# One order of work per engine and named PSUM banks, in place of one list and a round robin

**Trace summary.** The page is one execution under the profiler, slowest core; times in us unless marked ns, Lnnn a source line. Parts: engine busy times, 40 slices in busy tenths (PEclk is TensorE's granted clock), DMA queues, the critical chain, the costliest instruction groups (busy, mean ns, idle before and its releaser), DMA issues.

```text
span 190.6 us, 3128 instructions
## 1 busy us (share of the span) xinstructions
PE 179.8 (94%) x1094; PEld 136.8 (72%) x1094; DVE 136.9 (72%) x388; ACT 93.8 (49%) x162; POOL 36.0 (19%) x59
## 2 busy tenths in 40 slices
PE   6949899959989999999999999999999999999993
PEld 5717584426546889889555989887379888989883
DVE  3579997695567899997642999977028968853853
ACT  3237389639856331249868122497562234532220
POOL 4659601960320004402000000500000200000000
PEclk9999999996999999999999999999999999999999
DMA  5996000000000000000100000000100000010001
GB/s 150 255 224 156 2 3 0 0 2 0 5 0 0 0 3 2 0 0 3 55 0 0 3 0 0 2 3 2 55 0 3 0 0 3 0 57 0 3 0 55
DMA packets 11409, 5.00 MB, mean 26 GB/s; under 512 B 4913, under 2 KB 11281, under 8 KB 11393
## 3 DMA queue, kind: packets, MB, share of 16 engines
q1 hardware_dynamic: 10736, 4.24, 9.0%
q10 hardware_dynamic: 656, 0.56, 1.0%
HBM read 3.74 MB, written 1.05 MB: 25 GB/s over the span
## 4 chain that ended last, share of the span: by engine, by line
PE 84%; DVE 10%; ACT 2%; issue 2%; POOL 1%; DVEq 0%
PE bank L706 17%; PE bank L792 10%; PE bank L682 9%; PE bank L684 9%; PE bank L683 9%; PE bank L671 6%; PE bank L775 6%; PE bank L690 4%; PE bank L763 4%; PE bank L713 3%; DVE neg_max L556 3%; DVE xn L485 3%; PE bank L807 2%; ACT q_st L419 1%; PE bank L755 1%
## 5 line engine op out<-in xcount | busy, mean ns | idle before, releaser
L455 ACT ACTIVATE silu<-bank 128x512 f32<-128x512 f32 x36 | 21.5, 598 | 50.0 <-PE bank L684 47.3
L706 PEld LDWEIGHTS bank<-wd_sb,hid 128*128 128x128 f32 x288 | 35.8, 191 | 1.7 <-issue 0.2
L706 PE MATMUL bank<-wd_sb,hid 128*128 128x128 f32 x288 | 36.5, 275 | 0.0
L505 DVE TENSOR_TENSOR hid_u<-bank,silu 128x512 f32<-128x512 f32 (+1 forms) x33 | 22.1, 669 | 13.8 <-PE bank L684 12.6
L556 DVE TENSOR_REDUCE neg_max<-bank 128x4 f32<-128x308 f32 x64 | 26.7, 466 | 7.1 <-PE bank L763 7.1
L428 ACT ACTIVATE probs<-bank 102x512 f32<-102x512 f32 (+1 forms) x48 | 25.6, 608 | 8.8 <-PE bank L775 5.9
L510 DVE TENSOR_TENSOR hid<-bank,hid_u 128x512 f32<-128x512 f32 (+1 forms) x33 | 22.3, 675 | 1.1
L319 POOL TENSOR_SCALAR var_eps<-mean_var 128x4 f32<-128x4 f32 x8 | 1.8, 228 | 103.0 <-DVE mean_var L475 103.0
L775 PE MATMUL bank<-q_st,k_bd 128*102 128x512 f32 (+1 forms) x48 | 17.6, 437 | 0.5 <-ACT q_st L419 0.5
L763 PE MATMUL bank<-k_bd,q_st 128*128 128x308 f32 x64 | 16.4, 323 | 0.2
L682 PE MATMUL bank<-x2t_hi,wg_hi 128*128 128x512 f32 x36 | 16.4, 456 | 0.0
(11 more groups left out here) (110 smaller groups left out, 297.5 us busy)
## 6 DMA issues: line engine op xcount, KB each, us to landing
x_sb<-in_x SPq DMA_DIRECT2D x3, 256.0 KB, 6.1
out_y<-y_sb SPq DMA_DIRECT2D x3, 256.0 KB, 2.3
wg_sb<-in_gate SPq DMA_DIRECT2D x1, 512.0 KB, 4.7
wu_sb<-in_up SPq DMA_DIRECT2D x1, 512.0 KB, 4.5
wd_sb<-in_down SPq DMA_DIRECT2D x1, 512.0 KB, 4.1
out_y<-y_sb SPq DMA_DIRECT2D x2, 128.0 KB, 1.9
wk_sb<-in_wk ACTq DMA_DIRECT2D x1, 224.0 KB, 4.8
v_mask<-in_v_mask SPq DMA_DIRECT2D x1, 192.0 KB, 5.4
```

Of the source, the lines that this page charges most:

```text
L455: nc.scalar.activation(silu[:, u % 2], bank("gate", b, g)[:], ACT.Silu).then_inc(silu_done, 1)
L505: nc.vector.tensor_tensor(hid_u[:, u % 2, tok], bank("up", n, p)[:, tok], silu[:, u % 2, tok], ALU.mult).then_inc(hid_u_done, 1)
L706: ins = nc.tensor.matmul(acc_of(n, t)[:, t * D:(t + 1) * D], hid[:, u % 3, t * P:(t + 1) * P], wd_sb[:, p], start=(p == 0 and first), stop ...
```

**Timings so far.**

- time, median of 3 runs: 194.29 us (192.74 to 194.98)
- profiled execution, its time: 192.42 us
- its span in the profile: 190.6 us
- PE busy: 179.8 us (94%), 1094 matmuls
- VectorE (DVE) busy: 136.9 us (72%), 388 instructions
- ScalarE (ACT) busy: 93.8 us (49%), 162 instructions
- GpSimd (POOL) busy: 36.0 us (19%), 59 instructions
- chain that ended last: PE 84%, DVE 10%, ACT 2%, issue 2%, POOL 1%

**Computes.**

```python
def xattn(x, y):
    q, k, v = x @ wq + bq, y @ wk + bk, y @ wv + bv      # split in 16 heads of 8
    attn = softmax(einsum('bhqd,bhkd->bhqk', q, k) / sqrt(8))
    return einsum('bhqk,bhkd->bhqd', attn, v) @ wo + bo

def ffn(flat):
    topk_scores, topk_idx = top_k(flat @ router_w.T + router_bias, 2)
    combine = zeros((N, 16)).at[arange(N)[:, None], topk_idx].add(softmax(topk_scores))
    hidden = silu(einsum('nd,kde->nke', flat, gate_proj)) * einsum('nd,kde->nke', flat, up_proj)
    out = einsum('nk,nkd->nd', combine, einsum('nke,ked->nkd', hidden, down_proj))
    return out + (silu(flat @ sh_gate.T) * (flat @ sh_up.T)) @ sh_down.T

x = x + xattn(layernorm(x), ctx_768)
x = x + ffn(layernorm(x))
```

**Change tried.** Each engine gets an order of its own, and PE's names the bank (`@`) of every step that fills one; a count of each kind's steps in the engine's own order replaces the batch number in the waits, and every kind of PE step signals on a semaphore of its own in place of one per bank. An expert unit is no longer one step: gate, up, spread, silu, hid_u, hid and down are placed one by one. xt_hi, xt_lo, q_hi, q_lo and neg_max get a second buffer, silu and hid_u a third. x + bo, the second residual and the output are kept in x_sb itself, the gate and up weights are loaded into hid and hid_u ahead of their first use, and x2t and comb_t keep two batches in place of four. x of batch 1 is loaded ahead of v_mask. Adding bo on GpSimd now waits for the batch's norm. The warm-up is 24 matmuls of 256 columns in place of 18 of 512.

The list ORDER of before, in the kernel above, is taken out, as is the round robin. The core of the diff:

```diff
-WARM = 18
 EPS = 1e-5
+WARM = 24
+
+
+
+PE_ORDER = """
+            k2@0 v3@1 xt0@2 k1@3 v2@0 v0@4 k3@3 q0@2 v1@0 k0@5 xt1@1 place_q0@2 place_q0@0
+            place_q0@4 place_q0@2 q1@0 sq0@3 sq0@2 sq0@3 sq0@2 sq0@4 sq0@0 sq0@5 sq0@1 sq0@3 sq0@2
+            sq0@4 sq0@0 sq0@5 sq0@1 sq0@3 sq0@2 place_q1@4 place_q1@0 place_q1@5 sq1@4 place_q1@3
+            sq1@2 sq1@5 max0@5 sq1@2 sq1@3 sq1@4 sq1@0 sq1@1 sq1@2 sq1@3 sq1@4 sq1@0 sq1@1 st0@5
+            st0@2 st0@3 st0@4 st0@5 sq1@0 st0@2 sq1@1 st0@3 sq1@0 st0@4 weigh0@1 st0@4 st0@3 st0@2
+            st0@0 weigh0 xt2@0 weigh0 max1@2 xt3@0 den0@1 q2@3 inv0@1 st1@2 st1@4 st1@5 st1@1 q3@0
+            wo0@4 st1@5 st1@2 st1@1 weigh1@0 st1@1 st1@4 st1@2 st1@5 weigh1 st1@5 x2t0@2 place_q2@4
+            weigh1 sq2@2 gate0@4 router0@5 up0@2 den1@0 gate0@1 place_q2@4 up0@3 place_q2@1 sq2@4
+            gate0@0 inv1@2 up0@4 sq2@3 place_q2@1 gate0@5 down0 up0@1 comb0@5 sq2@2 gate0@4 sq2@3
+            spread0@1 spread0@5 spread0@2 up0@0 sq2@1 sq2@3 spread0@4 down0 sq2@1 gate0@3 sq2@0
+            sq2@5 up0@1 sq2@3 sq2@2 down0 spread0@3 gate0@5 sq2@1 sq2@2 up0@0 sq2@1 sq2@5 spread0@4
+            gate0@2 wo1@0 up0@2 max2@3 spread0@5 gate0@1 down0 up0@0 place_q3@2 spread0@3 st2@4
+            st2@1 down0 st2@2 st2@0 down0 st2@4 st2@1 x2t1@5 st2@2 st2@0 weigh2@3 st2@2 st2@5 st2@0
+            st2@1 gate1@4 weigh2 router1@0 sq3@4 down0 place_q3@5 weigh2 place_q3@4 sq3@0 place_q3@5
+            den2@3 sq3@4 up1@0 sq3@5 sq3@1 gate1@2 inv2@3 sq3@5 sq3@4 down0 sq3@0 sq3@1 sq3@5 down0
+            sq3@3 up1@1 sq3@5 sq3@0 gate1@4 down1 sq3@4 sq3@1 sq3@0 up1@5 wo2@4 gate1@0 comb1@5
+            up1@1 spread1@5 gate1@0 spread1@4 spread1@1 up1@3 max3@0 gate1@5 x2t2@2 down1 spread1@4
+            down1 st3@0 st3@4 st3@1 st3@5 router2@2 down1 st3@0 st3@4 down1 st3@5 st3@2 st3@0
+            weigh3@1 comb2@2 st3@5 st3@4 st3@0 weigh3 up1@0 weigh3 gate1@0 spread1@4 den3@1 up1@5
+            down1 gate1@1 spread1@5 up1@0 inv3@1 gate1@5 down1 up1@5 spread1@1 gate2@0 spread1@4
+            up2@5 down1 gate2@4 down1 up2@4 wo3@5 gate2@0 down2 up2@0 spread2@5 gate2@4 spread2@1
+            up2@0 down2 gate2@4 x2t3@1 up2@0 spread2@4 gate2@5 spread2@2 up2@1 router3@5 gate2@0
+            spread2@2 up2@1 down2 gate2@0 spread2@5 up2@4 down2 gate2@1 spread2@2 up2@3 down2
+            gate3@4 spread2@3 up3@1 down2 gate3@4 down2 up3@4 down2 gate3@1 down2 up3@1 comb3@4
+            gate3@3 down3 up3@3 spread3@4 gate3@1 spread3@2 up3@3 down3 gate3@2 down3 up3@2
+            spread3@3 gate3@1 spread3@4 up3@2 down3 gate3@4 down3 up3@4 spread3@2 gate3@1 spread3@3
+            up3@4 down3 spread3@3 down3 spread3@4 down3*2
+            """
+ACT_ORDER = """
+            ctx_rep2 ctx_rep0 ctx_rep3 ctx_rep1 k2 xt0 k1 k3 q0 k0 xt1 place_q0*4 q1 split_gate0
+            split_up0 place_q1*4 max0 st0*12 xt2 den_copy0 max1 xt3 inv0 st1*3 q3 st1 q2 st1*8 x2t0
+            place_q2 den_copy1 silu0*2 place_q2 gap_exp0 place_q2 silu0 place_q2 silu0 inv1 comb0
+            silu0*4 max2 silu0 place_q3 st2*5 x2t1 st2*6 silu1 st2 place_q3 gap_exp1 den_copy2
+            place_q3*2 silu1 inv2 silu1*2 comb1 silu1 max3 x2t2 silu1 st3*6 gap_exp2 st3*3 comb2
+            st3*3 den_copy3 silu1*2 inv3 silu1 silu2*5 x2t3 silu2*2 gap_exp3 silu2*2 silu3*3 comb3
+            silu3*6
+            """
+DVE_ORDER = """
+            moments0 norm0 split_wq0 k2 moments1 k1 xt0 v2 norm1 v3 q0 v1 v0 xt1 k0 k3 moments2
+            sq0*2 q1 sq0*14 split_router0 sq1*3 place_max0 moments3 sq1*13 place_max1 norm2 norm3
+            xt2 den0 xt3 att0 q3 wo0 q2 midnorm0 x2t0 sq2 route0 den1 hid0 sq2 hid_u0 combine0 sq2
+            hid_u0 att1 hid_u0 sq2*2 hid0*2 sq2*2 hid_u0 sq2 hid0 sq2*4 hid_u0 hid0 sq2*2 hid_u0
+            sq2*2 hid0 place_max2 wo1 hid_u0 hid0 midnorm1 hid_u0 hid0*2 x2t1 route1 sq3 combine1
+            sq3 den2 sq3*3 hid1 sq3*5 store0 sq3*3 hid_u1 att2 sq3*3 hid_u1 wo2 hid_u1 hid1
+            place_max3 midnorm2 hid_u1 hid1*3 x2t2 route2 combine2 hid_u1 hid1 den3 hid_u1 hid1
+            hid_u1 att3 hid_u1 hid1*2 hid2 store1 hid_u2 wo3 hid_u2 hid2 midnorm3 hid2 hid_u2 x2t3
+            hid2 hid_u2 hid2 hid_u2 route3 hid2 hid_u2 combine3 hid2 hid_u2*2 hid2*2 hid3 hid_u3
+            store2 hid_u3*2 hid3*2 hid_u3*2 hid3*2 hid_u3*2 hid3*2 hid_u3 hid3*2 store3
+            """
+POOL_ORDER = """
+            root0 place0 place2 place1 sel0 place3 root1 x_bo0 x_bo1 k_bd0*4 k_bd1*3 split_gate0
+            split_up0 k_bd1 k_bd2*2 root3 k_bd2*2 k_bd3*4 root2 x_bo2 x_bo3 midroot0 midroot1
+            midroot2 midroot3
+            """
...
+def steps(order):
+    seen, plan = {}, []
+    for word in order.split():
+        word, _, bank = word.partition("@")
+        word, _, times = word.partition("*")
+        kind, b = word[:-1], int(word[-1])
+        for _ in range(int(times or 1)):
+            part = seen.get((kind, b), 0)
+            seen[kind, b] = part + 1
+            plan.append((kind, b, part, int(bank) if bank else None))
+    return plan
+
+
+def counts(plan):
+
+    seen, count = {}, {}
+    for kind, b, part, _ in plan:
+        seen[kind] = seen.get(kind, 0) + 1
+        count[kind, b, part] = seen[kind]
+    return count
...
-        q_hi = sb("q_hi", [P, S], F32R)
-        q_lo = sb("q_lo", [P, S], F32R)
+        q_hi = sb("q_hi", [P, 2, S], F32R)
+        q_lo = sb("q_lo", [P, 2, S], F32R)
...
-        xt_hi = sb("xt_hi", [P, S], F32R)
-        xt_lo = sb("xt_lo", [P, S], F32R)
+        xt_hi = sb("xt_hi", [P, 2, S], F32R)
+        xt_lo = sb("xt_lo", [P, 2, S], F32R)
...
-        neg_max = sb("neg_max", [P, T, H])
+        neg_max = sb("neg_max", [P, 2, T, H])
...
+        bank_of, before, last_on = {}, {}, [None] * 6
+        for kind, b, part, k in PE_PLAN:
+            if k is not None:
+                bank_of[kind, b, part] = banks[k]
+                before[kind, b, part] = last_on[k]
+                last_on[k] = kind, b, part
...
+                    pool.wait_ge(ld["bo"], 16)
+                    pool.wait_ge(xn_ready[0], DVE_N["norm", b, 0])
+                    nc.gpsimd.tensor_tensor(x_sb[:, b], x_sb[:, b], bo_sb[:].unsqueeze(1).to_broadcast([P, T, D]),
+                                            ALU.add).then_inc(x_bo_ready, 1)
...
+            for kind, b, part, _ in POOL_PLAN:
+                if kind == "root":
+                    inverse_root(0, b)
+                elif kind == "midroot":
+                    inverse_root(1, b)
...
+                elif kind == "k_bd":
+
+                    g = part
+                    pool.wait_ge(ld["consts"], 16)
+                    pool.wait_ge(k_lo_ready, DVE_N["k", g, 0])
...
+                    act.wait_ge(max_ps, PE_N["max", b, 0])
                     for g in range(G):
                         a = slice(QUAD * g, QUAD * (g + 1))
+                        act.wait_ge(sq_ps, PE_N["sq", b, (T - 1) * G + g])
                         nc.scalar.activation(q_st[a, b % 2, g], bank("max", b, 0)[a, 0:S], ACT.Copy)\
...
-                nc.tensor.matmul(pd[:], warm[:, 0:P], warm[:], start=True, stop=True)
...
+                nc.tensor.matmul(acc[:, 0:2 * P], warm[:, 0:P], warm[:], start=True, stop=True)
```

More of the change, by code:

```diff
@@ L38, in build @@
     NU = NP + 1
+    NPB = 8
+    NS = 3
     SCALE = float(HD) ** -0.5
-    assert D == P and GK == KC[-1][1] and 2 * F == P and HG * HD == QUAD
+    assert D == P and 2 * F == P and HG * HD == QUAD
+    PE_PLAN, ACT_PLAN, DVE_PLAN, POOL_PLAN = (steps(o) for o in (PE_ORDER, ACT_ORDER, DVE_ORDER, POOL_ORDER))
+    PE_N, ACT_N, DVE_N, POOL_N = (counts(p) for p in (PE_PLAN, ACT_PLAN, DVE_PLAN, POOL_PLAN))
     ctx = ExitStack()
@@ L222, in build @@
[L222 to L245, removed]
@@ L265, in build @@
[L265 to L268, removed]
+        zeroed = sem("zeroed")
+        place_ready = sem("place_ready")
+        var_ready = [sem("var1_ready"), sem("var2_ready")]
+        rstd_ready = [sem("rstd1_ready"), sem("rstd2_ready")]
+        k_bd_ready = sem("k_bd_ready")
@@ L457, in _, with moments @@
         @block.vector
         def _(dve):
-            steps = [0]
+            taken = [0]
             def chain(ins):
                 ins.then_inc(dve_step, 1)
-                steps[0] += 1
-                dve.wait_ge(dve_step, steps[0])
-            def moments(which, n, src):
+                taken[0] += 1
+                dve.wait_ge(dve_step, taken[0])
+            def moments(which, b, src):
                 for t in range(T):
-                    if which == 0 and n == 0 and t % 2 == 0:
+                    if which == 0 and b == 0 and t % 2 == 0:
@@ L659, in _, with take, transposes @@
         @block.tensor
         def _(pe):
-            def take(*use):
-                if before[use]:
-                    pe.wait_ge(*released(*before[use]))
-                return banks[bank_of[use]], bank_ready[bank_of[use]]
-            def transposes(src, *use):
-                ps, ready = take(*use)
+            def take(*step):
```

(123 more changed lines are left out.)

695 lines of the change are left out of this document (330 added, 365 removed).

**Estimate beforehand.** TensorE, busy for 94% of the span, was taken as full after 60 us, so gains had to come ahead of the first expert unit: 194.3 - 2 - 0.5 = 191.8, say 192.0 us, range 187.5 to 196.5.

**After the run.** New time over old: 1.0084, so slower.

| | before | after |
|---|---|---|
| time, median of 20 runs each | 194.28 us (192.64 to 195.22) | 195.11 us (194.77 to 196.65) |
| profiled execution, its time and span | 192.42 us, 190.6 us | 196.65 us, 194.8 us |
| PE busy | 179.8 us, 1094 matmuls | 183.4 us, 1100 matmuls |
| DVE busy, ACT busy | 136.9 us, 93.8 us | 131.2 us, 99.1 us |

The kernel became slower, by a ratio of 1.0084 with a 95% interval of 1.0054 to 1.0114, where 192.0 us was forecast. The profiled execution of after is the longest of its 20 runs, and that of before, at 192.42 us, is shorter than all 20 of its runs, so the two spans stand 4.2 us apart where the medians stand 0.8 us apart. What follows is therefore read from stretches of the traces and settled by the times.

The account below looks back on a forecast made before the run.

Parts of the forecast that it names:

- what comes after 60 us can hardly shrink: Expert steps on TensorE after 60 us: already back to back, 20.00 of 20.00 us busy, so reordering gains hardly anything there.
- visible idle time: TensorE's gaps from 12 to 60 us, ahead of the experts: 2 us of 5.4 us idle recovered by work ready earlier.
- The transposition for the second layernorm of batch 0: Input of the first expert unit: expected at 56 to 58 us in place of 54.40 us.
- the shorter warm-up: Start of TensorE: 6.25 us becomes an estimated 4.2 us, but only about 0.5 us reaches the end.
- The way to the other side, 196.3 us: Batch 0's exponentials start 3 us later, paid less 1 us of early work; slower by over 1% had chance 0.24.

**Why the prediction was wrong.**

The forecast was 192.0 us, 2.3 us faster. The kernel takes 195.11 us against 194.28 us, a ratio of 1.0084 (1.0054 to 1.0114). Among the runs at a mean granted clock of 0.989 or more it is 195.1 us (194.88 to 195.49) against 192.6 us (192.3 to 193.0).

**The main cause is short waits of TensorE for ScalarE in the expert stage, which the new waits and the new bank names make.** From the first gate step on, TensorE (PE) loses 4.26 us in place of 1.85 us, measured from step start to step start. Two edits that leave every order of work as it is each take a part of this away. In the changed program ScalarE waits for its free buffer first and for TensorE second, before every silu and exponential; with these two waits exchanged and nothing else, the changed kernel takes 194.24 us, 0.9 us less (lost time 3.45 us). With other bank names in the later part and nothing else, it takes 194.45 us, 0.7 us less (3.60 us). The orders themselves are not cleared by this: at a clock of 0.989 or more the kernel with the waits exchanged takes 194.2 us, still 1.6 us more than the kernel before.

What the sequence of ScalarE's two waits does depends on the order around it. In a build with the old order of work, and the denominators summed in bank 7 as before, it puts function table loads of 1.28 us behind the matmul they used to overlap with, and the exchange takes the time from 195.50 to 193.35 us: ratio 1.0069 (1.0027 to 1.0111) without it, 0.9967 (0.9919 to 1.0014) with it, which is the level of before. In the changed kernel the load at 105.00 us is late in the same way (its silu starts 1.77 us after the last gate matmul, 0.43 us with the waits exchanged), but TensorE's steps next to it don't move. There the gain comes from another effect, which is there without a table load too: most silus start 0.49 us after the start of the last gate matmul in the changed kernel, and 0.43 us after it both before and with the waits exchanged, and an up step that waits for such a silu starts 0.06 us sooner. The Trainium skill, "Perfetto Trace Analysis", section "Identifying Dependency Chains", says that an instruction that waits for several engines may get a separate instruction ahead of it for the additional wait. These traces agree: the wait that the program names first stays with the activation, the second goes ahead of the table load. The Trainium skill, "ScalarE activation tables: per-element evaluation and per-set limits", section "What a function is on this engine", puts a switch between functions of different sets at 1283 ns; the rows here have 1.28 us.

Step by step:

1. *"PE's work stays the same but for the warm-up, so what comes after 60 us can hardly shrink."* It didn't shrink, but it grew, and that was not looked for. From the first gate step to the last down step 1.85 us were lost before and 4.26 us after. The windows say 20.00 of 20.00 us busy in both kernels, for a busy TensorE hides waits of a tenth of a microsecond. This is the first step that failed: growth behind 60 us was put at nothing, and the new waits and the bank names in the diff were read as bookkeeping.
2. The diff names the bank of each step, and eight times it gives an up step the bank of its own gate step, with one down step between. TensorE then waits for the silu: from the down step to the second up matmul it is 1.25 us, 1.19 us with ScalarE's waits exchanged and 1.13 us with another bank. That is 1.0 us for the eight, of which the exchange of the waits takes half. The new names from 94 us on gain 1.4 us in all and lose 0.73 us at one score step, which waits for its new bank. The two edits weren't run together; since they meet at the same places, an estimate from the steps' shifts is that they explain about 1.5 us of the 2.4 us, and about 0.9 us stay open.
3. The forecast took 2 us of the 5.4 us of visible idle time ahead of the experts as recovered. This is the second step that failed: 5.25 us are left in the profiled execution. The transposition for the second layernorm of batch 0 was forecast for 56 to 58 us and comes at 57.90 us, so the delay by the v, k and moments steps ahead of the first maxima was seen rightly. But nothing is gained in return. In the profiled execution, which has 6.8 us at the lower clock, the first gate step is 2.6 us later, for 0.7 us more of work done; in an execution at full clock, with 18 matmuls on zeros in TensorE's idle gap, the transposition comes at 56.05 us and the first gate step at 59.13 us, 0.7 us later than in the trace of before, which has 3.4 us at the lower clock, for the same 0.7 us of work. Putting off the maxima of batch 0 is paid at the end: 18 matmuls that put them off by 2.75 us cost 2.9 us (198.03 against 195.11 us).
4. The forecast gave the shorter warm-up 0.5 us. Nothing of it shows. It ends at 5.6 us, and TensorE then waits 1.66 us for the key weights, so the first matmul on them starts at 7.24 us in place of 7.53. In a build with the old order the old warm-up gave 195.83 us and the short one 195.50 us, with intervals that overlap.
5. The way to the other side, 196.3 us, started from the delay of batch 0, and the delay is real. It missed the short waits behind the first gate step, though, so where it comes near the measured time it does so for another reason.

What stays open: at a clock of 0.989 or more, and with the waits exchanged in both, the new orders with their banks take 194.2 us (193.27 to 194.53, 8 runs) and the old order with bank 7 takes 192.7 us (191.83 to 193.90, 8 runs); the medians of all 12 runs each are 194.24 and 193.35 us, and the intervals of the ratios (0.9985 to 1.0073, 0.9919 to 1.0014) overlap. So the new orders, their bank names and the denominators' bank together seem to cost about 1 us, and how much of it the orders cost for themselves isn't shown. Nor is it shown what the denominators' share of the pool of six banks costs: 196.08 us with it and 195.50 us without, both with the old order, overlapping too. The new ScalarE order also has four table loads more (12 against 8, 5.1 us of the 5.3 us that it is busier), as it sets silus between exponentials; no run took them away.

**What to carry to other kernels.**

Where an engine's instruction waits for two things, try it with the wait that ends last put first, on ScalarE above all: here the activation then started 0.06 us sooner, and a table load in front of it could overlap with the wait. Whether that moves the end depends on who waits for the activation: it gave 2.2 us with one order of work and 0.9 us with the other. A bank name that sends an up step to the bank its gate step had just filled cost 0.12 us here each time, and no row showed it as idle time. A rewrite of the order brings a rewrite of the waits; running the old order in the new program shows whether the program costs something by itself, though not what the new order costs. And where a page says that an engine is 100% busy, measure its steps from start to start before you call the stretch full.

**What the runs showed of the hardware.**

- The granted clock falls to 0.50 (1.2 of 2.4 GHz) at 31 us, after TensorE has stood idle for 2.73 us, and is back before 39 us. With 18 matmuls on zeros in the gap (27.07 to 29.38 us) it stays at 1.00. That this changed the median by only 0.2 us was not expected.
- The changed kernel has a low mean clock less often. In the runs of the kernel before that were taken beside the experiments, those at a mean clock of 0.989 or more (24 runs) take 192.3 to 193.0 us, those at 0.974 (28 runs) take 194.9 to 195.5 us. The changed kernel has one run of 20 at 0.974. Compared at 0.989 or more, the change costs 2.5 us (195.1 against 192.6) and not 0.8 us: the medians hide a part of it.
- The warm-up doesn't settle the clock behind it: it was 0.50 from 16 to 20 us in the profile of the build with 18 matmuls of 512 columns, and with 24 of 256 it was 1.00 there in one profile and 0.57 in another, both with the old order.
- An activation whose wait for TensorE is named second starts 0.49 us after the start of the last gate matmul, and 0.43 us after it with that wait named first. With a table load in front of it the two are 1.77 us and, at best, 0.43 us.
